# Row maximum joined on VectorE, shift and base on GpSimd, and a pair's events one slot later

## What was changed

The events move to later slots: `norm` from slot 5 to 5 in step 1 and 6 in step 2, `out` from 7 to 8, `q` and `flip` from 9 to 10, `wh` and `dst` from 11 to 12. DVE joins the two row maxima and negates the result in one operation of 128x1 behind the second copy; three operations of ScalarE that did this fall away. The shift and the base, two operations of ScalarE behind the exponential, become two of GpSimd (`origin`), ahead of `target`; ScalarE waits for them in `guess`, ahead of its second operation.

```diff
--- before.py
+++ after.py
@@ -106,8 +106,6 @@
         msq = sb("msq", [P, 2])
         var = sb("var", [P, 4])
         mx = sb("mx", [P, 4, 2])
-        nmx0 = sb("nmx0", [P, 4])
-        rise = sb("rise", [P, 4])
         nmax = sb("nmax", [P, 4])
         shift = sb("shift", [P, 4])
         base = sb("base", [P, 4])
@@ -206,6 +204,8 @@
         ks_ready = sem("ks_ready")
         lg_full = sem("lg_full")
         lg_copied = sem("lg_copied")
+        nmax_ready = sem("nmax_ready")
+        base_ready = sem("base_ready")
         ex_done = sem("ex_done")
         q2_ready = sem("q2_ready")
         st_read = sem("st_read")
@@ -302,17 +302,17 @@
             G = NP * n + g
             if g + 2 < NP and s == 3:
                 yield ("form", G + 2, 0)
-            if 2 <= g < NP + 2 and s == 5:
+            if 2 <= g < NP + 2 and s == 5 + n:
                 yield ("norm", G - 2, 0)
-            if 2 <= g < NP + 2 and s == 7:
+            if 2 <= g < NP + 2 and s == 8:
                 yield ("out", G - 2, 0)
-            if g >= 2 and n == 0 and s == 9:
+            if g >= 2 and n == 0 and s == 10:
                 yield ("q", G - 2, 0)
-            if g >= 3 and n == 1 and s == 9:
+            if g >= 3 and n == 1 and s == 10:
                 yield ("flip", G - 3, 0)
-            if g >= 3 and n == 1 and s == 11:
+            if g >= 3 and n == 1 and s == 12:
                 yield ("wh", G - 3, 0)
-            if g >= NP + 1 and n == 1 and s == 11:
+            if g >= NP + 1 and n == 1 and s == 12:
                 yield ("dst", G - 3, 0)
 
         for n_ in range(STEPS):
@@ -567,6 +567,14 @@
                         pl.drain()
                 last.then_inc(poly_ready, 1)
 
+            def origin(T):
+                k = T % 4
+                one = slice(k, k + 1)
+                pool.wait_ge(nmax_ready, T + 1)
+                pl.tensor_tensor(shift[:, one], nmean[:, one], nmax[:, one], ALU.subtract)
+                pl.drain()
+                pl.tensor_tensor(base[:, one], poly[:, k, 0:1], shift[:, one], ALU.subtract).then_inc(base_ready, 1)
+
             def target(T):
                 one = slice(T % 4, T % 4 + 1)
                 pool.wait_ge(ex_done, T + 1)
@@ -648,9 +656,11 @@
                             scale(g - 2, spread_1, scale_1)
                         continue
                     there = [tile_no(n, g + 1, j) for j in range(2)]
+                    origin(there[0])
                     target(there[0])
                     density(n, there[0])
                     shortfall(n, there[0])
+                    origin(there[1])
                     target(there[1])
                     if n:
                         second_parts(there[0])
@@ -740,24 +750,16 @@
             def exps(T):
                 k = T % 4
                 one = slice(k, k + 1)
-                act.wait_ge(lg_copied, 2 * T + 2)
-                sc.activation(nmx0[:, one], mx[:, k, 0:1], ACT.Identity, scale=-1.0)
-                sc.activation(rise[:, one], mx[:, k, 0:1], ACT.Relu, bias=mx[:, k, 1:2], scale=-1.0)
-                sc.drain()
-                sc.activation(nmax[:, one], rise[:, one], ACT.Identity, bias=nmx0[:, one], scale=-1.0)
-                sc.drain()
+                act.wait_ge(nmax_ready, T + 1)
                 sc.activation(exps_of(T), exps_of(T), ACT.Exp, bias=nmax[:, one], scale=1.0,
                               accum_out=zrow[:, one]).then_inc(ex_done, 1)
-                act.wait_ge(poly_ready, T // 2 + 1)
-                sc.activation(shift[:, one], nmax[:, one], ACT.Identity, bias=nmean[:, one], scale=-1.0)
-                sc.drain()
-                sc.activation(base[:, one], shift[:, one], ACT.Identity, bias=poly[:, k, 0:1], scale=-1.0)
 
             def guess(n, T):
                 k = T % 4
                 one, part = slice(k, k + 1), poly[:, k, :]
                 act.wait_ge(ex_done, T + 1)
                 sc.activation(lnz[:, one], zrow[:, one], ACT.Ln, scale=1.0 / N)
+                act.wait_ge(base_ready, T + 1)
                 sc.drain()
                 sc.activation(ell[:, one], lnz[:, one], ACT.Identity, bias=shift[:, one], scale=1.0
                               ).then_inc(ell_ready, 1)
@@ -1087,6 +1089,10 @@
                 v.tensor_scalar(exps_of(T).rearrange("p (u c) -> p u c", u=2)[:, :, CH * half:CH * half + CH],
                                 ps_lg[:], 1.0, None, ALU.mult, ALU.max, accum_out=mx[:, k, half:half + 1]
                                 ).then_inc(lg_copied, 1)
+                if half:
+                    v.drain()
+                    v.tensor_scalar(nmax[:, k:k + 1], mx[:, k, 0:1], mx[:, k, 1:2], -1.0, ALU.max, ALU.mult
+                                    ).then_inc(nmax_ready, 1)
 
             def squares(G):
                 dve.wait_ge(tp_out, ring["form", G, 0] + 1)
```

## What the kernel has to compute

```python
def _top_p_attention(X, W1, W2, W3):
    q = X @ W1.T @ W2.T
    k = X @ W3.T
    logits = q @ k.T / TAU
    probs = jax.nn.softmax(logits, axis=-1)
    idx = jnp.argsort(-probs, axis=-1)
    sp = jnp.take_along_axis(probs, idx, axis=-1)
    cs = jnp.cumsum(sp, axis=-1)
    keep_sorted = cs - sp < TOP_P
    ...
    A = probs * mask
    return A / jnp.maximum(A.sum(-1, keepdims=True), 1e-12)
R = S + jnp.eye(N, dtype=X.dtype)
R = R / R.sum(-1, keepdims=True)
for n in range(STEPS):          # STEPS = 2
    A = _top_p_attention(Xa, W1, W2, W3)
    Xf = R @ Xf
    Xa = A @ Xa
    Z = Z + Xf @ U1[n].T + Xa @ U2[n].T
h = X + Z
# layer norm of h, x = x + that, then the graph attention layer
# (masked softmax over adj > 0) and x = x + its output
```

## Where the time went without the edit

| | before |
|---|---|
| median of 3 runs (lowest, highest), us | 2549.69 (2545.6, 2551.28) |
| profiled execution: its own time; span, us | 2553.14; 2551.3 |
| busy, share of span | PE 80%, PEld 70%, DVE 80%, ACT 73%, POOL 30% |
| chain that ended last | PE 33%, DVE 23%, ACT 18%, issue 11%, DVEq 9% |
| in 500 to 700 us (step 1), busy of 200 us | PE 184.98, DVE 175.54, ACT 164.23, POOL 63.95 |
| in 1400 to 1600 us (step 2), busy of 200 us | PE 154.79, DVE 172.42, ACT 162.77, POOL 77.24 |

### One profiled run, no edit

How to read it: one execution, slowest core, us unless ns; L and a number is a source line. 1 busy time by engine, 2 the same in 40 slices (tenths; PEclk the granted TensorE clock), 3 DMA queues, 4 the chain that set the end, 5 groups by cost and what they waited for, 6 DMA issues and landing times.

```text
span 2551.3 us, 44283 instructions
## 1 busy us (share of the span) xinstructions
PE 2041.6 (80%) x15407; PEld 1788.0 (70%) x15407; DVE 2050.3 (80%) x3882; ACT 1852.5 (73%) x2915; POOL 772.4 (30%) x1545
## 2 busy tenths in 40 slices
PE   6389999999899993487887786868488882899898
PEld 3168877888787891276776676767377881888888
DVE  4798888888888803988798888888988744999996
ACT  3978888788877637999877797878389621666665
POOL 3243233232433202433444343423244301111110
PEclk9689999999999996699988898989799895999999
DMA  3012222222222341022333332332133336455451
GB/s 95 4 53 91 95 93 90 83 95 92 86 91 89 101 134 27 4 87 75 74 58 77 73 82 59 68 86 62 35 79 83 104 79 202 178 196 186 176 198 57
DMA packets 77104, 235.89 MB, mean 92 GB/s; under 512 B 11424, under 2 KB 56352, under 8 KB 56352
## 3 DMA queue, kind: packets, MB, share of 16 engines
q1 hardware_dynamic: 76080, 232.50, 30.5%
q10 hardware_dynamic: 752, 0.16, 0.0%
HBM read 220.30 MB, written 12.34 MB: 91 GB/s over the span
## 4 chain that ended last, share of the span: by engine, by line
PE 33%; DVE 23%; ACT 18%; issue 11%; DVEq 9%; ACTq 3%; DMA 2%; SPq 0%; POOL 0%; POOLq 0%
PE ps_lg L1506 5%; PE ps_tp L1550 4%; PE ps_r L1560 4%; PE ps_r L1575 4%; PE ps_a L1575 4%; ACT unread L782 4%; PE ps_a L1560 4%; ACT e_ring L749 3%; DVE cand L1172 3%; DVEq L1418 3%; DVE e_ring L1408 3%; DVE w_buf L1165 3%; DVE e_ring L1087 3%; DVEq L1234 2%; PE ps_r L1710 2%
## 5 line engine op out<-in xcount | busy, mean ns | idle before, releaser
L854 ACT COPY at_ring<-ps_tp 128x512 f32<-128x512 f32 x512 | 288.8, 579 | 296.2 <-PE ps_tp L1550 291.7
L1506 PE MATMUL ps_lg<-k_t,q_cur 64*128 64x512 f32 x1024 | 291.5, 693 | 195.4 <-DVE e_ring L1087 188.9
L782 ACT ACTIVATE unread<-e_ring,minus,rate 128x4096 uint8<-128x4096 f32 x108 | 410.6, 3802 | 4.6
L1550 PE MATMUL ps_tp<-ident,e_ring 128*128 128x128 f32 x1728 | 280.8, 288 | 114.4 <-ACT at_ring L854 114.1
L1087 DVE TENSOR_SCALAR_CACHE_REDUCE e_ring<-ps_lg 128x2048 f32<-128x2048 f32 x108 | 247.5, 2292 | 122.5 <-PE ps_lg L1506 118.3
L1172 DVE MAX8 cand<-w_buf 128x8 f32<-128x256 f32 x1024 | 340.1, 411 | 0.1
L1550 PEld LDWEIGHTS ps_tp<-ident,e_ring 128*128 128x128 f32 x1728 | 207.4, 147 | 184.3 <-ACT at_ring L854 137.3
L573 POOL TENSOR_SCALAR tgt<-zrow 128x1 f32<-128x1 f32 x64 | 128.5, 2008 | 609.4 <-ACT e_ring L749 487.2
L1506 PEld LDWEIGHTS ps_lg<-k_t,q_cur 64*128 64x128 f32 x1024 | 98.4, 206 | 299.0 <-DVE e_ring L1087 194.4
L1165 DVE SCALAR_TENSOR_TENSOR w_buf<-e_ring,hi 128x4096 f32<-128x4096 f32 x54 | 242.2, 4485 | 68.5 <-ACT hi L845 60.4
L1291 DVE SCALAR_TENSOR_TENSOR e_ring<-e_ring,vst 128x4096 f32<-128x4096 f32 x43 | 191.3, 4482 | 20.7 <-issue 20.7
(11 more groups left out here) (363 smaller groups left out, 4897.1 us busy)
## 6 DMA issues: line engine op xcount, KB each, us to landing
adj_ring<-in_adjt SPq DMA_DIRECT2D x128, 1024.0 KB, 5.1
e_ring<-in_adj SPq DMA_DIRECT2D x16, 2048.0 KB, 7.9
adj_ring<-in_adj SPq DMA_DIRECT2D x16, 2048.0 KB, 7.6
q_cur<-q_scratch SPq DMA_DIRECT2D x64, 64.0 KB, 2.5
e_ring<-in_x SPq DMA_DIRECT2D x4, 512.0 KB, 6.8
z_scratch<-z_out SPq DMA_DIRECT2D x16, 128.0 KB, 1.8
k_t<-z_scratch SPq DMA_DIRECT2D x16, 128.0 KB, 2.1
k_t<-in_x SPq DMA_DIRECT2D x16, 128.0 KB, 2.3
```

Of the source, the lines that this page charges most:

```text
L782: sc.activation(unread[:], exps_of(T), (ACT.Relu, ACT.Sign)[kind], bias=minus1[:], scale=rate[:, k:k + 1], accum_out=sums[:, k, kind:kind ...
L854: sc.copy(at_ring[:, i % 4, :], ps_tp[:, use % 2, :]).then_inc(tp_out, 1)
L1506: mm = t_.matmul(ps_lg[:, u, 512 * c:512 * c + 512], q_cur[rows, g % 2, P * j:P * j + P], k_t[rows, col:col + 512], start=True, stop=True)
L1550: mm = t_.transpose(bank[:, P * i:P * i + P], exps_of(T)[:, P * blk:P * blk + P], ident[:])
```

## Forecast, written ahead of the run

It took TensorE as nearly always busy in the first attention step, DVE or ScalarE as setting the pace in the second. Terms -20 + 3 + 5 = -12 us, and 5 us less for transpose waits, gave about 2533 us, range 2500 to 2568.

## On the chip

Slower: a run takes 2.2% more time than it did.

The changed kernel takes 2607.57 us (2607.41 to 2609.64, 4 runs) where the kernel before takes 2547.74 us (2545.6 to 2551.28, 4 runs): a ratio of 1.0221, interval 1.02 to 1.0241. It is slower by some 57 us by that ratio (the two medians printed here lie 60 us apart; the ratio is used from here on). 2533 us had been forecast, with a range up to 2568.

What follows compares the result with a forecast made beforehand.

Steps and rivals of the forecast that it cites:

- the one of -20 us: First attention step: ScalarE's 1.4 us less per tile (20 us at most) and later events (7 us), 20 of 27 us taken.
- the 5 us more for step 2: Second attention step: a further gain of 5 us from waits for transposes.
- gained 7 us from that in step 1: First attention step: later events let TensorE do one more slot during a pass, 0.5 us in each of 14 pairs.
- the idle 15 us per 200 us: TensorE's idle time in the first attention step, said to cap the gains of later events and ScalarE's saving.
- 4.7 had been forecast: Second attention step: ScalarE's stall in us for GpSimd's base, queued behind a norm's scale and slowed beside DVE's pass.
- The term of 5 us: Second attention step: loss from stalls for GpSimd's base, +16 us at most, taken as +5 us since DVE's settling hides some.
- Taking 3 us for it: DVE's added drain and 128x1 operation: 0.2 us per tile, 13 us gross, half on its path in step 2, +3 us.
- The strongest way to the other side: Base stalls ScalarE in 12 norm-scaling pairs, 56 us unhidden, against 30 us gained: 2576 us; slower overall had chance 0.21.

## Afterwards

### Why the prediction was wrong

It forecast 2533 us, faster by 17 us than the 2549.69 us known then, and the kernel takes 2607.57 us, slower by 2.2% (some 57 us). The main cause is the later event slots; the second is the base that moved to GpSimd. Moved by themselves the slots took the kernel to 1.0145 of before (+36 us). With the row maximum joined on DVE the ratio goes from 0.9883 (old slots) to 1.0107 (new ones), so on top of that part they cost 57 us. The shift and base on GpSimd cost 1.1%, some 28 us, with either set of slots. Against both stands the row maximum alone with its gain of 28 us. In shares of the time before, -1.2% for the row maximum, +2.2% for the slots and +1.1% for the base make the +2.2% that was measured, to rounding. The term that failed is the one of -20 us for the later slots and ScalarE's saving together, with the 5 us more for step 2: in place of these -25 us, row maximum and later slots together measured +29 us (2580.25 us against 2551.49).

**The later slots: the sign was wrong.** The prediction held that TensorE gets one more slot of work done during a long pass of ScalarE, gained 7 us from that in step 1 and took another 5 us for waits in step 2. (It also held that the idle 15 us per 200 us cap the gains of step 1 at 20 us; from 160 to 900 us that idle time is 51.5 us, so it is no such cap.) It looked at TensorE's side alone. ScalarE runs its program in order too, and its copy of an event can't start before TensorE has done that slot's products and the event itself. In the old slots that copy stood behind a long pass, during which TensorE had got there: ScalarE waited for `out` once in step 1, for 3.2 us. In the new slots it stands directly ahead of the guess and a counting pass of 3.80 us: with the slots alone moved, ScalarE waits for it 13 times in step 1, 22.3 us in total, and 25.1 us in 12 times in step 2 (7.6 before). Meanwhile the bank that TensorE needs next is freed only behind that pass, so TensorE waits in its turn: at `q` up to 3.2 us at a time, 41.1 us in total, where it had waited 39.9 us in two shorter waits a pair. In step 2 `norm` waits up to 3.6 us, 41.6 us in total, for a bank behind the exponential, while other waits for these banks shrink by 51.3 us. So the extra slot of work bought no shorter waits in sum; it made single waits longer.

That the slots cost 36 us alone and 57 us with the row maximum is shown by the runs, and so is that moving `norm` and `out` is enough: with only these two later the kernel took 2603.48 us, 1.0207 of before, and in its step 1, where only `out` differs, 36 us were lost by the last pair. How the 12 us that this kernel then loses in step 2 divide between `norm` and `out` was not separated, and whether the other four events would lose anything by themselves was not tried. Which waits the cost of all events together consists of is read from the traces, and two things that the prediction put at nothing make up its sum there:

- The granted clock of TensorE. The prediction read 0.99 in step 1 and took it as fixed. Over the whole run the same 15407 multiplications kept TensorE busy 2041.6 us at a mean granted clock of 0.911 before, 2058.1 us at 0.903 with the slots alone moved, and 2067.8 us at 0.898 with only `norm` and `out` moved: 16.5 of the 30.8 us and 26.2 of the 49.0 us by which the profiled spans grew. In the changed kernel it is 2061.8 us at 0.902, 20.2 of 54.3 us. With `norm` and `out` later TensorE waited 4.73 us at one place in step 1 (one of 14 waits, 63.3 us in all), its clock then read 0.50 (the lower of its two levels, 1.2 GHz), and eight products took 1.93 us in place of 1.06. The row maximum alone goes the other way: 2027.8 us at 0.917, 13.8 of the 32.3 us by which its span is shorter.
- A load. SyncE issues the load of `adj_ring` behind its store of what the event `wh` made, and `wh` is one slot later. TensorE waited 5.5 us for this load before, 22.4 us with the slots alone moved and 39.0 us in the changed kernel, but 3.0 to 3.4 us in the kernels that left `wh` where it was. With the slots alone moved that is 16.9 us more, where TensorE's time without work grew by 14.3 us in all; in the changed kernel it is 33.5 us more, of 34.1 us.

**What ScalarE sheds: right alone, lost in company.** The prediction took 20 us for 1.4 us less per tile, with the later slots' gain in it. The row maximum alone, 0.8 us per tile, gained 28 us with the old slots, more than the prediction gave the whole saving, 16 us of it within step 1. With the later slots nothing of it was left in step 1 (10 us lost by the last pair, against 7 with the slots alone), and over the whole kernel it gained 0.4% (from 1.0145 to 1.0107, with intervals that overlap). In step 1 the trace says where it went: the time that ScalarE is early at `out` it waits there. Its waits for `out` in step 1 grew from 22.3 us (slots alone) to 31.7 us with the row maximum shed and to 40.3 us with shift and base shed too, that is from 1.7 to 2.4 and 2.9 us each: the 1.2 us more are most of the 1.5 us that ScalarE saved around one exponential (5.23 us from the first operation to the copy before, 3.71 us after). Here work that was taken from ScalarE ahead of its meeting with TensorE mostly lengthened the wait at the meeting.

**The base on GpSimd: the mechanism was right, its size and its cover were not.** The prediction foresaw that GpSimd, which computes an earlier norm's scale first, takes up the base only when DVE has begun a pass of 4.48 us, and that a 128x1 operation then takes as long as the pass. So it came in the changed kernel: in one pair of step 2 the row maximum was ready at 1399.36, the shift began at 1410.10, the base took 4.25 us beside DVE's pass instead of 0.19 us, and ScalarE stood idle for 6.49 us where 4.7 had been forecast. The term of 5 us rested on the hope that where DVE settles rows the wait is covered. The whole move cost 28 us, of the 55.5 us of waits: with the base back on ScalarE the changed kernel fell to 2580.25 us. The queueing is most of it, and this was shown by the order alone: with the shift and base done ahead of that scale the kernel took 2585.25 us, 22 us less, with no slow base left. With the later slots most of the price reaches TensorE through the load behind `wh`: its wait for that load is 20.0 us with the base on ScalarE and 39.0 us with the base on GpSimd. With the old slots that wait stays at 3.0 and 3.4 us, and the price is the same. What stays are the starts of the two steps, which the prediction did not see: there the base stands behind GpSimd's work on the means and variances of the first two pairs, and ScalarE waits for it, 16.1 us in 2 times. The Trainium skill, page "SBUF — State Buffer", section "SBUF: two separate sides", says that when a DVE operation with two SBUF inputs starts first, it holds the port pair which it shares with GpSimd for the whole instruction, and that a GpSimd operation that reads SBUF waits in full. The trace agrees: `base`, started 0.27 us behind a pass with two inputs, took 4.25 us, and 0.19 us in the median of its 64 times.

**DVE's own part was small, as forecast.** Its new operation takes 0.21 us, 64 times, and the kernel with the row maximum alone gained 28 us with that included. Taking 3 us for it was not what went wrong.

**The strongest way to the other side was priced at 56 us of waits for `base`,** and 2576 us. The waits were 55.5 us, but that the two figures meet is luck: 12 stalls of 4.7 us in step 2 had been reckoned, and it was 11 of uneven length, two of them, 15.1 us together, at the starts of the steps; and half of the waits cost nothing. That way left out the slots, without which the kernel would have stayed at 0.9991 of before.

### What to carry to other kernels

A hand-over between two in-order engines has two sides. Before an event is moved, ask of each engine what it does directly ahead of it and directly behind it: a copy belongs behind the copying engine's long pass, when the producer has had the time, and not ahead of the next one, where its wait delays the pass and the bank freed behind it. A third engine can stand behind the event as well: here SyncE's next load was behind a store that waits for it. And look at how long single waits of TensorE become, not only at their sum: here one wait of a pair in place of two, with nearly the same sum, went with a lower granted clock. When a small operation is moved to an idle engine, read what stands ahead of it in that engine's program and what each item there waits for; 0.4 us of work at the wrong place cost 28 us here, and the idle share of 30% said nothing of that.

### What the runs showed of the hardware

- A GpSimd operation on 128x1 values (`base`) takes 0.19 us, or 4.25 to 4.26 us when it starts beside DVE's SCALAR_TENSOR_TENSOR of 128x4096 (4.48 us).
- The load of `adj_ring` (1024 KB) landed 5.1 us after its issue in the median, and 14.4 us at most in the kernel before; the loads that TensorE waited for in step 2 were used some 14 us after their issue.
- Joining two row maxima took ScalarE three operations and 0.82 us; DVE does it in one of 0.21 us. With the slots and the rest unchanged this alone is worth 1.2% (0.9883 of before).
- TensorE's granted clock fell behind long waits: 1.00 until 556 us, 0.50 from 560 to 564 us behind a wait of 4.73 us (norm and out later), and eight multiplications of 128x129 took 1.93 us in place of 1.06. Waits of 2.44 us in the kernel before were followed by it once (593.38 us: 1.93 us) and once not (541.60 us: 1.06 us).
